# New prelude with pixel sums on TensorE, and a new passage into sampling with distances on VectorE

### What does this kernel compute?

```python
def _gn(v, G=32, eps=1e-05):
    B_, H_, W_, C_ = v.shape
    g = v.reshape(B_, H_, W_, G, C_ // G)
    m = jnp.mean(g, axis=(1, 2, 4), keepdims=True)
    s = jnp.var(g, axis=(1, 2, 4), keepdims=True)
    return ((g - m) / jnp.sqrt(s + eps)).reshape(v.shape)

def _L0_conv_ref(msa, ...):
    mu = jnp.mean(msa, axis=-1, keepdims=True)
    var = jnp.mean(jnp.square(msa - mu), axis=-1, keepdims=True)
    x = (msa - mu) * jax.lax.rsqrt(var + 1e-05) * ln_g + ln_b
    q, k, v = x @ Wq * scaling, x @ Wk, x @ Wv        # 8 heads of 32
    gate = jax.nn.sigmoid(x @ Wg + bg)
    attn = jax.nn.softmax(jnp.einsum('bqihd,bkihd->bihqk', q, k), axis=-1)
    out = jnp.einsum('bihqk,bkihd->bqihd', attn, v)
    return (gate * out) @ Wo + bo

def _dcnv2(x, kernel, bias, offset_kernel, offset_bias):
    off = conv3x3(x, offset_kernel) + offset_bias      # 18 offsets, 9 masks
    # bilinear samples of x at (pixel + tap + offset), times sigmoid(mask),
    # contracted with kernel, plus bias
    ...

x = x + _L0_conv_ref(_gn(x), ...)
x = x + _L1_conv_ref(_gn(x), ...)
```

### What was edited?

Prelude: TensorE sums the pixels of X and of the squares in pieces of four tiles (256 columns, four row groups), VectorE folds them, and a second small matmul closes them; VectorE squares a quarter of the image. The first two tiles are normalized and rooted first, then six more on VectorE, and the others come in chunks of four: GpSimd adds the bias to X and makes Y chunk by chunk, VectorE takes their statistics in steps 3 to 8, and GpSimd runs the Newton steps (three, before four). The four loads of the value weights move to ScalarE's queue. TensorE gets idle matmuls between these parts. Passage: the ScalarE table of the square root is loaded in step 34, two idle matmuls stand ahead of the offset bias, the distances are all taken on VectorE, and the second tile's weights, turn and first product stand ahead of the branch on VectorE, TensorE and ScalarE.

```diff
-WARM_FIRST, WARM_AT, WARM_UP = 14, 4, 6
+WARM_FIRST, WARM_AT, WARM_UP = (10, 6, 4, 8), 4, 6
...
@@ -218,8 +219,10 @@
                 body(t, t)

         N_W, N_SMALL, N_PAD = 14, 13, 2 * YB
-        PRE = 4
-        STATS = (PRE, NT // 2), (NT // 2, NT)
+        PRE, PRE2 = 2, 8
+        CHUNK = 4
+        STATS_AT = {3 + i: (j, j + CHUNK) for i, j in enumerate(range(PRE2, NT, CHUNK))}
+        ROOTS = (PRE, PRE2), (PRE2, NT // 2), (NT // 2, NT)
         RESULTS = 0, 8, 16, 24, 30, NT
         TURN_AT, TURNED = NT + 1, (0, 8, 14, 15)
         STORED = 0, 8, 16, 24, NT - 1
...
@@ -265,12 +268,9 @@
                 half = slice(C * r, C * r + C)
                 weights.append((wqkg[half, 0:2].rearrange("c a f -> c (a f)"), w))
                 weights.append((wqkg[half, 2], Wg[:, r * P:r * P + P]))
-            for r in range(2):
-                for h2 in range(2):
-                    weights.append((wv[C * r:C * r + C, h2].rearrange("c (hp d) -> c hp d", d=DH), Wv.rearrange("c (hp h d) -> c h hp d", h=2, d=DH)[:, h2]))
             weights += [(dst[C * h:C * h + C], src.rearrange("(c o) -> c o", o=1)) for dst, src in ((lng, ln_g), (lnb, ln_b)) for h in range(2)]
             weights += [(bgr[:, a:a + 1], bg.rearrange("(a p o) -> a p o", a=2, o=1)[a]) for a in range(2)]
-            assert len(weights) == N_W
+            assert len(weights) + 4 == N_W
             for dst, src in weights:
...
+            nc.gpsimd.memset(over32[:], 1.0 / 32).then_inc(S["over_ok"], 1)
             nc.gpsimd.memset(eps[:], EPS).then_inc(S["ones_ok"], 1)
             nc.gpsimd.memset(zeros[:], 0.0).then_inc(S["zeros_ok"], 1)
             nc.gpsimd.memset(vv[:, :, :, :, DH:].rearrange("p b l hp v -> p (b l hp v)"), 2.0).then_inc(S["twos_ok"], 1)
+            done = [0]
+            def roots(n):
+                first, last = ROOTS[n]
+                var, r, h = mv[:, first:last, 1], rstd[:, first:last], lroot[:, first:last]
+                def chain(ins):
+                    done[0] += 1
+                    ins.then_inc(S["newton"], 1)
+                    pool.wait_ge(S["newton"], done[0])
+                pool.wait_ge(S["seed_ok"], n + 1)
+                for i in range(3):
+                    chain(nc.gpsimd.tensor_tensor(h, r, r, ALU.mult))
+                    chain(nc.gpsimd.tensor_tensor(h, h, var, ALU.mult))
+                    chain(nc.gpsimd.tensor_scalar(h, h, -0.5, 1.5, ALU.mult, ALU.add))
+                    last_ = nc.gpsimd.tensor_tensor(r, r, h, ALU.mult)
+                    if i < 2:
+                        chain(last_)
+                last_.then_inc(S["std_ok"], 1)
+            def ys(first):
+                shape = [P, CHUNK, C]
+                at = slice(first, first + CHUNK)
+                nc.gpsimd.tensor_tensor(Y[:, at], tiles(X, first, first + CHUNK), ab[:, 0, 0].unsqueeze(1).to_broadcast(shape), ALU.mult).then_inc(S["ytmp_ok"], 1)
+                pool.wait_ge(S["ytmp_ok"], (first - PRE2) // CHUNK + 1)
+                nc.gpsimd.tensor_tensor(Y[:, at], Y[:, at], ab[:, 1, 0].unsqueeze(1).to_broadcast(shape), ALU.add).then_inc(S["y_ok"], 1)
+            def xbias(first):
+                at = tiles(X, first, first + CHUNK)
+                nc.gpsimd.tensor_tensor(at, at, bob[:].unsqueeze(1).to_broadcast([P, CHUNK, C]), ALU.add).then_inc(S["xbias"], 1)
+
             pool.wait_ge(S["ab_ok"], 1)
-            for i, (at, upto) in enumerate(STATS):
-                part = slice(at, upto)
-                shape = [P, upto - at, C]
-                nc.gpsimd.tensor_tensor(Y[:, part], tiles(X, at, upto), ab[:, 0, 0].unsqueeze(1).to_broadcast(shape), ALU.mult).then_inc(S["ytmp_ok"], 1)
-                pool.wait_ge(S["ytmp_ok"], i + 1)
-                nc.gpsimd.tensor_tensor(Y[:, part], Y[:, part], ab[:, 1, 0].unsqueeze(1).to_broadcast(shape), ALU.add).then_inc(S["y_ok"], 1)
-
+            roots(0)
             pool.wait_ge(S["small_in"], 16 * N_SMALL)
-            pool.wait_ge(S["y0_ok"], 2)
-            pool.wait_ge(S["y_ok"], 2)
-            nc.gpsimd.tensor_tensor(X[:], X[:], bob[:].unsqueeze(1).to_broadcast([P, NT, C]), ALU.add).then_inc(S["xbias"], 1)
+            pool.wait_ge(S["y0_ok"], 4)
+            xbias(0)
+            ys(8)
+            xbias(4)
+            ys(12)
+            xbias(8)
+            ys(16)
+            xbias(12)
+            ys(20)
+            roots(1)
+            xbias(16)
...
@@ -456,18 +494,6 @@
             pool.wait_ge(S["a_ok"], 1)
             pool.wait_ge(S["kwd_ok"], 1)
             nc.gpsimd.tensor_scalar(kwd[:].rearrange("p k f -> p (k f)"), kwd[:].rearrange("p k f -> p (k f)"), a_c[:, 0:1], None, ALU.mult).then_inc(S["kwd_ok"], 1)
-            pool.wait_ge(S["ty_ok"], 1)
-
-            for first, last in HATS[1:]:
...
-
             def gather(j, b):

                 if not isinstance(j, int) or j >= NB:
...
             load_x(act, 1)
-            for q, ready in ((0, "x_inA"), (1, "x_inB")):
-                act.wait_ge(S[ready], 32)
-                part = slice(q * HALF, q * HALF + HALF)
-                nc.scalar.activation(SQ[:, part], X[:, q::2], ACT.Square).then_inc(S["sq"], 1)
+            for r in range(2):
+                for h2 in range(2):
+                    act.dma_start(wv[C * r:C * r + C, h2].rearrange("c (hp d) -> c hp d", d=DH),
+                                  Wv.rearrange("c (hp h d) -> c h hp d", h=2, d=DH)[:, h2]).then_inc(S["w_in"], 16)
+            act.wait_ge(S["x_inA"], 32)
+            nc.scalar.activation(SQ[:, 0:HALF], tiles(X, 0, HALF), ACT.Square).then_inc(S["sq"], 1)
+            act.wait_ge(S["x_inB"], 32)
+            nc.scalar.activation(SQ[:, HALF:HALF + HALF // 2], tiles(X, HALF, HALF + HALF // 2), ACT.Square).then_inc(S["sq"], 1)

             act.wait_ge(S["var"], 1)
             nc.scalar.activation(broot[:], gvar[:], ACT.Sqrt).then_inc(S["root"], 1)
             act.wait_ge(S["ones_ok"], 2)
-            act.wait_ge(S["bn_ok"], 2)
+            act.wait_ge(S["bn_ok"], 1)
             nc.scalar.activation(lroot[:, 0:PRE], mv[:, 0:PRE, 1], ACT.Sqrt, bias=eps[:, 0:1]).then_inc(S["lroot_ok"], 1)
...
@@ -543,6 +581,7 @@
                     act.wait_ge(S["sub_ok"], j + 1)
                     nc.scalar.activation(pr[:, b], pr[:, b], ACT.Exp, scale=DH ** -0.5).then_inc(S["P_ok"], 1)
                 if t == TURN_AT + 1:
+                    nc.scalar.activation(warm[:], eps[:], ACT.Sqrt)
                     turned(0)
                 if t == TURN_AT + 2:
...
@@ -603,6 +642,7 @@
             mask(1, 0)
             mask(1, 1)
             body(0, 0)
+            body(1, 1)

             def samples_T(j, b):
...
-            def coefficients(n):
-
-                sums = bank[7][:, 0:2 * C].rearrange("p (s g c) -> p s g c", s=2, c=CG)
-                dve.wait_ge(S["tot"], n)
-                nc.vector.tensor_reduce(gst[:], sums, AX.X, ALU.add).then_inc(S["mean"], 1)
...
-            for q, ready in ((0, "x_inA"), (1, "x_inB")):
-                dve.wait_ge(S[ready], 32)
-                nc.vector.tensor_reduce(stat[:, q, 0], X[:, q::2].rearrange("p j c -> p c j"), AX.X, ALU.add)
...
-            nc.vector.tensor_tensor(Y[:, 0:PRE], Y[:, 0:PRE], ab[:, 1, 0].unsqueeze(1).to_broadcast([P, PRE, C]), ALU.add).then_inc(S["y0_ok"], 1)
...
+            dve.wait_ge(S["x_inB"], 32)
+            nc.vector.tensor_tensor(SQ[:, HALF + HALF // 2:], tiles(X, HALF + HALF // 2, NT), tiles(X, HALF + HALF // 2, NT), ALU.mult).then_inc(S["sqd"], 1)
+            for q, (ready, b) in enumerate((("xs_ps", 5), ("sqs_ps", 4))):
+                dve.wait_ge(S[ready], 1)
+                nc.vector.tensor_reduce(part[:, q], bank[b][:, 0:256].rearrange("p (j g c) -> p g j c", g=GROUPS, c=CG), AX.XY, ALU.add).then_inc(S["part_ok"], 1)
+            m1, e2 = bank[7][:, 0:GROUPS], bank[7][:, GROUPS:2 * GROUPS]
+            a, b = (ab[:, i, 0].rearrange("p (g c) -> p g c", c=CG) for i in range(2))
+            wide = [P, GROUPS, CG]
+            dve.wait_ge(S["tot"], 1)
+            nc.vector.tensor_copy(gst[:], m1).then_inc(S["mean"], 1)
+            dve.wait_ge(S["mean"], 1)
+            nc.vector.tensor_tensor(gsq[:], gst[:], gst[:], ALU.mult).then_inc(S["mean"], 1)
+            dve.wait_ge(S["mean"], 2)
+            nc.vector.scalar_tensor_tensor(gvar[:], e2, EPS, gsq[:], ALU.add, ALU.subtract).then_inc(S["var"], 1)
+            dve.wait_ge(S["root"], 1)
+            nc.vector.reciprocal(a, broot[:].unsqueeze(2).to_broadcast(wide)).then_inc(S["ga_ok"], 1)
+            dve.wait_ge(S["ga_ok"], 1)
+            nc.vector.scalar_tensor_tensor(b, gst[:].unsqueeze(2).to_broadcast(wide), -1.0, a, ALU.mult, ALU.mult).then_inc(S["ab_ok"], 1)
+            def y_here(first, last, n):
+                shape = [P, last - first, C]
+                nc.vector.tensor_tensor(Y[:, first:last], tiles(X, first, last), ab[:, 0, 0].unsqueeze(1).to_broadcast(shape), ALU.mult).then_inc(S["y0_ok"], 1)
+                if n == 0:
+                    dve.wait_ge(S["ab_ok"], 1)
```

(142 more changed lines are left out.)

61 lines of the change are left out of this document (6 added, 55 removed).

### What did one profiled run look like?

How to read it: one execution, slowest core, us unless ns; L and a number is a source line. 1 busy time by engine, 2 the same in 40 slices (tenths; PEclk the granted TensorE clock), 3 DMA queues, 4 the chain that set the end, 5 groups by cost and what they waited for, 6 DMA issues and landing times.

```text
span 306.5 us, 13114 instructions
## 1 busy us (share of the span) xinstructions
PE 249.8 (81%) x5498; PEld 207.9 (68%) x5498; DVE 204.1 (67%) x662; ACT 163.1 (53%) x381; POOL 75.4 (25%) x178
## 2 busy tenths in 40 slices
PE   0075655998889988898889869529999999999994
PEld 0074544877767767677767655329999999999993
DVE  1778975477878777777887660997556556557430
ACT  3312332366666666666666451315676666766661
POOL 1069961122222223222222340491000000000000
PEclk9995555799999999999999977967999999999999
DMA  8330000000020001000100012201222222222261
GB/s 138 49 69 0 3 0 2 2 5 2 4 38 2 4 2 35 10 2 2 24 19 4 2 32 63 87 25 53 77 95 81 94 88 90 94 80 96 82 150 37
DMA packets 23908, 13.38 MB, mean 44 GB/s; under 512 B 19562, under 2 KB 19818, under 8 KB 23850
## 3 DMA queue, kind: packets, MB, share of 16 engines
q1 hardware_dynamic: 21770, 12.02, 15.0%
q10 hardware_dynamic: 2080, 0.52, 1.0%
HBM read 10.19 MB, written 2.34 MB: 41 GB/s over the span
## 4 chain that ended last, share of the span: by engine, by line
PE 66%; DVE 15%; ACT 10%; issue 4%; DMA 2%; POOL 0%; SPq 0%; ACTq 0%; DVEq 0%; POOLq 0%
PE psum L1139 14%; PE psum L1129 12%; PE psum L1056 9%; PE psum L1020 7%; ACT pT L533 6%; PE psum L1150 6%; PE psum L995 4%; ACT vv L540 3%; PE psum L1030 3%; PE psum L984 3%; PE psum L1112 3%; DVE xh L697 2%; DMA X<-in_x 2%; PE psum L989 2%; DVE bst L662 1%
## 5 line engine op out<-in xcount | busy, mean ns | idle before, releaser
L583 ACT ACTIVATE wsT<-psum 128x384 f32<-128x384 f32 x96 | 40.6, 491 | 18.6 <-PE psum L1129 18.1
L1129 PE MATMUL psum<-ident,ws 128*128 128x128 f32 x288 | 40.4, 288 | 8.1 <-DVE ws L837 8.1
L1139 PE MATMUL psum<-wsT,win 128*64 128x80 f32 x1024 | 43.6, 239 | 0.4 <-ACT smp L589 0.4
L834 DVE TENSOR_TENSOR ws<-tg 128x144 f32<-128x144 f32 (+2 forms) x192 | 42.7, 292 | 0.0
L1139 PEld LDWEIGHTS psum<-wsT,win 128*64 128x64 f32 x1024 | 38.3, 140 | 5.9 <-ACT wsT L583 5.2
L1129 PEld LDWEIGHTS psum<-ident,ws 128*128 128x128 f32 x288 | 32.5, 146 | 10.6 <-DVE ws L837 8.5
L1056 PE MATMUL psum<-xT,wqkg 64*128 64x128 f32 x384 | 33.4, 310 | 7.0 <-ACT vv L540 4.8
L589 ACT ACTIVATE smp<-psum 128x320 f32<-128x320 f32 x64 | 24.5, 435 | 21.7 <-PE psum L1139 21.7
L851 DVE TENSOR_TENSOR SQ<-psum,Y 128x64 f32<-128x64 f32 x32 | 7.2, 224 | 42.4 <-PE psum L1150 42.4
L526 ACT ACTIVATE qk<-psum 128x512 f32<-128x512 f32 x32 | 19.1, 597 | 30.3 <-PE psum L1056 30.3
L1056 PEld LDWEIGHTS psum<-xT,wqkg 64*128 64x128 f32 x384 | 27.7, 208 | 10.9 <-issue 8.0
(11 more groups left out here) (151 smaller groups left out, 408.9 us busy)
## 6 DMA issues: line engine op xcount, KB each, us to landing
win<-padded SPq DMA_DIRECT2D x32, 128.0 KB
win<-padded SPq DMA_DIRECT2D x32, 124.0 KB
out<-SQ SPq DMA_DIRECT2D x6, 128.0 KB, 3.5
padded<-X SPq DMA_DIRECT2D x42, 16.0 KB
X<-in_x SPq DMA_DIRECT2D x2, 256.0 KB, 6.0
X<-in_x ACTq DMA_DIRECT2D x2, 256.0 KB, 6.0
padded<-X SPq DMA_DIRECT2D x16, 14.0 KB
out<-SQ SPq DMA_DIRECT2D x2, 96.0 KB, 3.1
```

The source lines that it names most:

```text
L583: nc.scalar.activation(wsT[:, b, 3 * a:3 * a + 3].rearrange("s k t -> s (k t)"), bank[a][:, 0:3 * P], ACT.Copy).then_inc(S["wsT_ok"], 1)
L834: i = nc.vector.tensor_tensor(to, across.unsqueeze(3).to_broadcast([P, 3, TX, n]), down[:, :, y0:y0 + n].unsqueeze(2).to_broadcast([P, 3, ...
L1129: i = nc.tensor.transpose(bank[k // 3][:, k % 3 * P:k % 3 * P + P], ws[:, b, k], ident[:])
L1139: i = nc.tensor.matmul(bank[3 + s_ // 4][C * g:C * g + C, 0:LO * 64].rearrange("c (k r n) -> c k r n", k=LO, r=2)[:, :, :, s_ % 4 * SH:s_ ...
```

### How fast was the old version?

| what | value |
|---|---|
| median of three executions | 307.83 us (306.93 to 308.2) |
| profiled execution, its time | 308.29 us |
| span of the profiled execution | 306.5 us |
| TensorE busy | 249.8 us, 81% |
| VectorE busy | 204.1 us, 67% |
| ScalarE busy | 163.1 us, 53% |
| GpSimd busy | 75.4 us, 25% |
| chain that ended last, TensorE's part | 66% |
| chain that ended last, VectorE's part | 15% |

### Did it help?

Change in run time: -5.8%.

The changed kernel took 288.69 us (median of four, 288.51 to 291.21) against 307.38 us for the kernel before beside it (304.77 to 308.2): ratio 0.9425, 95% interval 0.9347 to 0.9502. The ratio is that of the mean times; that of the medians is 0.9392. The profiled execution has a span of 286.8 us, 306.5 us before.

The account below looks back on a forecast made before the run. The prediction took waits between engines, not TensorE's work, to bound the kernel in both places changed. Prelude 12 us less and passage 7 us less: 307.8 - 12 - 7 = 288.8 us, predicted as 289 us, range 283 to 296 us.

Parts of the forecast that it names:

- both parts: Prelude and passage into sampling: the prelude was to take 12 us less, the passage 7 us less.
- The step that failed: Prelude: with statistics spread over six steps and Newton chain on GpSimd, steps 0 to 4 take some 4.5 to 5 us each.
- Step 4's projection: Prelude, TensorE: the projection of attention step 4 was to start near 43 us instead of 56.5 us.
- what the later steps give back: Attention steps 3 to 8: VectorE gets four tiles of statistics in each, which gives back 1.5 us.
- The first projection: Prelude: shorter sums and only two tiles ahead of the first step bring it about 4 us forward.
- part of the prelude's loss: Prelude: VectorE operations stretched while GpSimd works beside them, named as one cause of the waits; no separate size given.
- two changes together: Passage: second table ahead of the branch and GpSimd silent; TensorE's 7.55 us wait mostly goes, about 6 us.
- The table load of 1.28 us: Passage: this load leaves the path, a gain of near 1 us.
- The forecast's strongest way to a slower kernel: TensorE's more broken rhythm holds the half clock through ten further attention steps, 2.5 us more each: 314 us; slower 0.03.

### Why was the prediction right, and where it was wrong?

The main cause of the 18.7 us (307.38 to 288.69 us) is that serial work and waits left VectorE's list where TensorE stood waiting for it. In the passage this is shown. The distances taken off GpSimd carry it: beside them VectorE's products for a tile's table took 3.84 us where they take 1.17 us. With the distances alone put back on GpSimd the kernel took 296.0 us, and with the whole old passage put back 295.3 us.

In the prelude, worth 12.5 us in the trace at the attention's end, two places carry about 10 us: the sums, coefficients and a first round of only two tiles (first projection at 20.64 us, 25.70 us before), and the Newton steps that went to GpSimd (step 3's projection to step 4's in 12.66 us before, and 5.5 us less with them gone and the statistics still in two lumps). In the second place 3.56 us are TensorE's wait behind the Newton steps, and most of the other 2 us are the full clock that was back within that step. Both sizes are read from traces. That VectorE's list sets this stretch is shown: with three chains of Newton steps on VectorE the kernel took 299.2 us, 10 us more. But that kernel has two chains more on VectorE than the kernel before, and neither the earlier first projection (new sums, two tiles first, weight loads on another queue) nor the one old chain was undone by itself.

- The total, 289 us forecast, 288.69 us measured, and both parts came out near: prelude 12 us forecast, 12.5 us in the trace and 11.1 us by the kernel with the old passage; passage 7 us forecast, 7.9 us in the trace and 6.6 us by that same kernel.
- The step that failed: it said that the change spreads the statistics over six steps and moves the Newton steps away, and that steps 0 to 4 therefore run at TensorE's pace. The spreading is not what pays. With the statistics back in two lumps, and GpSimd's normalizing in long pieces, the kernel took 290.15 us, ratio 0.9426 to the kernel before, where the changed one has 0.9425; with the long pieces alone it took 288.21 us. That leaves some 2 us for the spreading. With the two lumps step 4 came at 46.6 us, 6.25 us later than in the changed kernel, and all but 2.3 us of that was made up later: the same statistics (0.98 us for four tiles) lengthen a step wherever VectorE is the busy engine, in steps 5 to 8 to 4.7 and 5.3 us from 4.05 us.
- Two terms were mis-sized with opposite signs. Step 4's projection was put at 43 us and came at 40.4 us; what the later steps give back was put at 1.5 us and was 3.6 us: 3.2 us of statistics, 0.8 us of an xh that waited for GpSimd's fill of ws, less 0.5 us gained elsewhere. The first projection was forecast 4 us earlier and came 5.1 us earlier. The 43 us does not follow from the forecast's own steps either: four steps of 4.5 to 5 us from a first projection near 21.7 us end at 39.7 to 41.7 us, and the four steps took 19.7 us. The errors cancel in the sum, which is luck.
- One gain in the prelude was left lying. The first transpose came 7.4 us earlier (24.75 to 17.31 us), the projection behind it only 5.1 us, because VectorE normalizes six more tiles and takes their statistics and seeds before it hands TensorE the projection's input: TensorE waits 3.03 us there.
- The forecast laid part of the prelude's loss on VectorE operations stretched while GpSimd works beside them. That wait is real, and it ends with GpSimd's operation: an xh of 0.34 us took 3.58 us and ended 0.08 us behind a bias sum of 4.50 us. The Trainium skill's page "SBUF — State Buffer", section "Who interferes with whom", says that the port pair the two engines share is an exclusive lock, so that the later one blocks fully, for VectorE instructions in certain fast modes and, against a GpSimd instruction that reads that memory, for those with two inputs in it. By that rule the wait should end with the other's operation; the traces agree, in both kinds (the xh, and the table products, 1.17 us alone and 3.84 us beside the distances). Its price depends on slack: with GpSimd's pieces 512 and 1,024 elements long in place of 256, two xh took 1.27 and 1.43 us in place of 0.73 and 0.85 us and the kernel 288.2 us, no difference. On a chain of small dependent operations nothing hides it: with the Newton steps on VectorE again, the first nine operations took 5.0 us instead of 2.
- In the passage the forecast named two changes together, the second table ahead of the branch and GpSimd silent. With the new order and the distances on GpSimd the gain is gone (296.0 us), so the order alone carries nothing. With the distances on VectorE it may still have its part; that kernel, distances on VectorE and table behind the branch, was not run, so this stays open. The table load of 1.28 us was forecast at near 1 us and gave 0.9 us; that is the difference in the convolution's start. The clock, which the forecast left out there, gave another 1.0 us: the convolution's first pieces ran less long at half. They take 7.2 to 7.5 us in the traces of four kernels with the table load in step 34 and the idle matmuls, and 8.6 us in that with the whole old passage; the two were not undone one by one.
- The forecast's strongest way to a slower kernel was a half clock held through ten attention steps. It didn't come; the full clock came at 32 us, 25 us earlier than before. But the clock is no main cause: with the idle matmuls put back as before the kernel took 289.1 us; in a kernel with the same prelude where it rose 4 us later, the two steps from step 2's projection to step 4's were 1.2 us longer; and with the statistics in two lumps it stayed at half until about 44 us and the kernel took 290.15 us. It adds to a wait: with the Newton steps on VectorE, TensorE stood idle for 2 to 3 us in steps 4 and 8, and half the clock was granted for most of the next step, in the one trace taken.

### What carries over to other kernels?

Ask of each engine's serial work whether the busiest engine waits for it at that moment, and move that first: taking the distances off GpSimd was worth some 7 us, and three chains of Newton steps on VectorE cost 10 us, while spreading statistics over later steps brought step 4 forward by 6 us and kept some 2 us of it. VectorE and GpSimd did not run beside each other for free here: work on GpSimd paid where VectorE's next operations had slack (an xh of 1.43 us cost nothing) and not where they stood in TensorE's way (table products of 3.84 us instead of 1.17 us). In the passage the cheapest place for GpSimd's 11.8 us was VectorE itself, where four tiles' distances take 0.89 us. And read a gain at the end of the stage, not at its start, because 16.1 us at step 4 were 12.5 us thirty steps on.
